# Plain attention: the maximum pair moves behind the block of sums on TensorE

**Profiler page.** The page is one execution under the profiler, slowest core; times in us unless marked ns, Lnnn a source line. Parts: engine busy times, 40 slices in busy tenths (PEclk is TensorE's granted clock), DMA queues, the critical chain, the costliest instruction groups (busy, mean ns, idle before and its releaser), DMA issues. The chain is left out here.

```text
span 2180.6 us, 33018 instructions
## 1 busy us (share of the span) xinstructions
PE 1715.1 (79%) x12968; PEld 647.7 (30%) x12968; DVE 1649.1 (76%) x2114; ACT 1480.9 (68%) x2167; POOL 293.6 (13%) x267
## 2 busy tenths in 40 slices
PE   5279999999999995675768888888888888643990
PEld 3012222222222221454322222222222222542760
DVE  4799999999999964997668888888888888661122
ACT  4148777877787785332469999999999999211220
POOL 3300000000000000441420000000000000027456
PEclk9579999999999997797889999999999999956995
DMA  4200010000000001001431111111111110003552
GB/s 141 90 2 23 30 36 27 24 24 34 35 24 23 27 2 78 1 0 37 167 129 53 44 46 55 57 56 50 44 49 56 56 56 3 4 13 102 162 145 76
DMA packets 75013, 113.45 MB, mean 52 GB/s; under 512 B 7600, under 2 KB 60794, under 8 KB 69744
## 3 DMA queue, kind: packets, MB, share of 16 engines
q1 hardware_dynamic: 70192, 99.06, 12.9%
q0 software_dynamic: 4672, 12.36, 1.7%
HBM read 77.68 MB, written 33.55 MB: 51 GB/s over the span
## 5 line engine op out<-in xcount | busy, mean ns | idle before, releaser
L1042 DVE TENSOR_REDUCE den<-exps 128x1 f32<-128x1024 f32 x512 | 603.4, 1215 | 124.7 <-ACT exps L1017 124.5
L757 ACT ACTIVATE probs<-psS 128x512 f32<-128x512 f32 x1024 | 556.4, 596 | 205.7 <-PE psS L661 204.2
L778 DVE TENSOR_REDUCE max_of_halves<-psM 128x2 f32<-128x1024 f32 x512 | 617.8, 1223 | 46.1 <-PE psM L630 16.9
L1017 ACT ACTIVATE exps<-cpsS 128x1024 f32<-128x1024 f32 x512 | 527.6, 1120 | 0.0
L949 PE MATMUL cpsS<-rotary_stack 128*128 128x512 bf16 x1024 | 298.5, 384 | 74.0 <-ACT exps L1017 64.9
L681 PE MATMUL psO<-probs,plain_v 128*9 128x256 f32 x4096 | 317.4, 382 | 4.9 <-issue 2.2
L1019 ACT ACTIVATE cprobs<-cpsS 128x1024 f32<-128x1024 f32 x256 | 286.9, 1121 | 5.7 <-PE cpsO L983 3.5
L630 PE MATMUL psM<-plain_top 64*128 64x512 bf16 x1024 | 212.3, 395 | 56.6 <-DVE max_of_halves L778 40.1
L932 PE MATMUL cpsS<-rotary_stack 128*128 128x512 bf16 (+3 forms) x768 | 194.9, 331 | 61.4 <-ACT cprobs L1019 49.7
L661 PE MATMUL psS<-plain_top 64*128 64x512 bf16 x1024 | 213.5, 388 | 7.4 <-issue 6.1
L661 PE MATMUL psS<-plain_rest 64*128 64x512 bf16 x1024 | 207.8, 378 | 0.0
(11 more groups left out here) (207 smaller groups left out, 1779.7 us busy)
## 6 DMA issues: line engine op xcount, KB each, us to landing
rotary_stack<-q_parts SPq DMA_DIRECT2D x48, 192.0 KB
rotary_stack<-k_parts SPq DMA_DIRECT2D x48, 192.0 KB
rotary_stack<-q_rot_parts SPq DMA_DIRECT2D x48, 192.0 KB
rotary_stack<-k_rot_parts SPq DMA_DIRECT2D x48, 192.0 KB
e_w<-in_L_ffn_w SPq DMA_DIRECT2D x32, 256.0 KB, 2.9
q_parts<-p_part SPq DMA_DIRECT2D x16, 384.0 KB, 4.4
k_parts<-p_part SPq DMA_DIRECT2D x16, 384.0 KB, 3.6
plain_top<-q_parts SPq DMA_DIRECT2D x64, 96.0 KB
```

The lines of the kernel that those rows point to most:

```text
L757: act.activation(pr[n % SLOTS_P][:, h, :], psS[u % RING][:, :], ACT.Exp, scale=SCALE).then_inc(s_e, 1)
L778: dve.tensor_reduce(mh[g % 2][:, :, hh, t, kh:kh + 1].rearrange("p e o -> p (e o)"), psM[n % 2][:, :, :], AX.X, ALU.max).then_inc(s_r, 1)
L1017: act.activation(ex[y % EX][:, :, :], psS[n % 3][:, :, :], ACT.Exp, scale=SCALE).then_inc(s_e, 1)
L1042: dve.tensor_reduce(den[:, at:at + 1], ex[y % EX][:, :, :], AX.XY, ALU.add).then_inc(s_ds, 1)
```

**Old kernel.**

| what | before |
|---|---|
| median of 3 runs | 2182.06 us (2181.8 to 2183.73) |
| profiled execution, time / span | 2182.4 / 2180.6 us |
| plain attention | about 130 to 845 us of the span |
| 600 to 700 us: PE / DVE / ACT busy | 97.55 / 92.23 / 79.39 us of 100 |
| granted TensorE clock there | 1.00 (of 2.4 GHz) |

**Task.**

```python
qkv = jnp.einsum('bnd,ed->bne', layernorm(x), W_qkv)
qkv = qkv.reshape(b, n, 16, 3, 8).transpose(3, 0, 2, 1, 4)
q, k, v = qkv[0], qkv[1], qkv[2]
A = jax.nn.softmax(jnp.einsum('bhnd,bhmd->bhnm', q, k) / sqrt(8), axis=-1)
x = x + jnp.einsum('bhnm,bhmd->bhnd', A, v).transpose(0, 2, 1, 3).reshape(b, n, 128)
```

**Change tried.** In each round the block of sums (`earlier`) is called ahead of the maximum pair (`next_pair`), in both rounds of a half. The turn of the maxima and the merge keep their place, directly ahead of the second round's scores.

```diff
                     two_scores(g, half, 0)
                     if half == 13 and g + 2 < G:
                         tops_of(g + 2)
+                    earlier(g, half, 0)
                     next_pair(g, half, 0)
-                    earlier(g, half, 0)
                     if half == MERGE_AT and g:
                         merge_turn(g - 1)
                     if half == 14 and g + 1 < G:
                         max_turn(g + 1)
                     two_scores(g, half, 2)
+                    earlier(g, half, 1)
                     next_pair(g, half, 1)
-                    earlier(g, half, 1)
```

**Predicted.** TensorE, nearly always busy at about 1.33 us a round, was taken to bound the attention. Losses of 8 and 6 us made about +14 us, with some for margins: 2197 us, 0.7% slower, range 2185 to 2209.

**Outcome.** Slower: a run takes 0.74% more time than it did.

The changed kernel takes 2197.56 us (median of 8 runs, 2195.49 to 2199.42), the kernel before 2181.68 us (8 runs): ratio 1.0074, 95% interval 1.0063 to 1.0085. The profiled execution took 2198.92 us with a span of 2197.1 us; its instruction count is unchanged at 33018.

What follows compares the result with a forecast made beforehand.

Steps and rivals of the forecast that it cites:

- two losses of 8 and 6 us: Later group starts, 15 x 0.55 = 8 us, and longer waits of blocks opening a half, 30 x 0.2 = 6 us.
- The undisturbed round stays as long as it was: Attention rounds on TensorE: same matmuls and same two shape switches, so about 1.33 us each, unchanged.
- the strongest way to a faster kernel: TensorE's rounds shrink as pair and scores follow without a gap: 0.04 us in some 480 rounds, 2177 us; chance of faster 0.10.
- The block that opens a half of the queries loses the pair that filled its wait: At 30 opening blocks, the pair's slot of about 0.2 us comes on top of the wait: 6 us.
- The start of the group is later by the block's slot: Last pair ahead of the turn starts 0.55 us later, delaying shift, transfer and next group's scores: 15 times, 8 us.
- Merges change by 2 us at most: At the merges, the block may reach its half's last exponential slightly earlier; change at most 2 us either way.
- the unexplained 1 us for margins: Whole kernel: "some for the margins", an allowance added to the +14 us without a stated cause.

**Why the prediction was right in its time and wrong in one step.**

The forecast was 2197 us, 0.7% slower, from two losses of 8 and 6 us. Measured: 2197.56 us, 15.9 us slower than the 2181.68 of the kernel before.

**The main cause** is that the maximum pairs (the matmuls of `next_pair`, whose results VectorE reduces to maxima) now reach VectorE later in each round. The shift of the next group's scores waits for the reductions of these pairs, and TensorE waits for the shift at the group's start. From the round with `max_turn` (the first of half 14) to the next group the stretch grew from 6.141 to 6.783 us, 14 times, 9.0 of the 16.1 us by which the attention got longer. With the turn of the maxima moved ahead of the pair, so that one reduction fewer stands ahead of the shift, the hold vanished and the kernel took 2180.59 us, with all pairs still behind their blocks of sums. The second cause is the block that opens a half of the queries, 6.2 us.

**The undisturbed round stays as long as it was: right.** Eight rounds with nothing special average 1.325 us before and after. Maximum pair and scores do follow each other more closely now (0.23 us from pair to scores in the round that was read), but the scores now meet the block, and that step takes 0.31 us, as the step from pair to block took 0.30 before. The Trainium skill, on the page "TensorEngine Tiling (Array Packing)", section "Key Properties", says that changing the tiling mode drains TensorE. The trace agrees as far as the longer step ahead of the block goes: 0.31 against 0.23 us. The change alters which neighbour stands at the switch, and not the number of switches. So the strongest way to a faster kernel, rounds shorter by 0.04 us, did not come about.

**The block that opens a half of the queries loses the pair that filled its wait, 30 x 0.2 us: right, with one place fewer.** It was 29 x 0.215 = 6.2 us. With the pairs put back ahead of the block in just those two rounds of a group the kernel took 2191.39 us, 6.2 us less. The Trainium skill, on the page "PSUM — Partial Sum Buffer", section "Engine vs sequencer instructions", has matmuls start and complete in program order; the trace agrees, since the pair was issued only after the waiting block, though VectorE had read the pair's bank 1.4 us earlier in the round that was read (the block's weights waited 0.6 us in the kernel before and about 0.8 after).

**The start of the group is later by the block's slot, because the one pair ahead of the turn is: the step that failed, not in its size but as the whole cause.** The prediction had the pair move back by the 0.55 us that a block takes on TensorE, 15 times, and took this one pair for all that the shift waits for. The late pair is indeed enough for the loss: with the three pairs ahead of it put back in front of their blocks, the opening rounds too, and this pair left late, the kernel took 2191.20 us, the time of the opening rounds alone, and the shift came 2.66 us behind the scores of its round, against 2.65 after the change and 2.01 before it. But it is not the only thing late. With that pair alone put back, the shift still came at 2.48 us, the kernel took 2193.38 us, and 0.17 of the 0.64 us at each group's start came back. VectorE reduces three pairs without a gap from the group's maxima to the shift, and the last pair of the group before those maxima; all of these were late, the maxima by 0.65 us. In the kernel before, that queue and the one pair were ready at nearly the same time (397.2 and 397.3 us in the group that was read), so the pair alone explained the shift's start, and the queue stood hidden beside it. With all four pairs early, and the opening rounds too, the kernel took 2183.63 us. The shift needs both.

**The term was mis-sized twice, and the errors partly cancelled.** It was 15 x 0.55 = 8 us; it is 14 x 0.642 = 9.0 us. The slot was too small by 0.09 us: the pair now starts 1.07 us behind the scores of its round, where it was 0.44. And the last group's start has no pair ahead of its turn, so one of the 15 did not move (1.77 us for its last interval before and after).

**Merges change by 2 us at most: right.** They lose 2.7 us and get back about 2 us.

That the time came out within 0.6 us is in part luck: the two losses were put at 14 us together and measured 15.2, and the unexplained 1 us for margins made up most of what was missing.

**What to carry to other kernels.**

On an engine that issues in program order, as TensorE did here with pair and block, work that is ready is worth most directly ahead of an instruction that will wait: move it behind, and the wait is paid in full (here 0.2 us at 29 places). Before undoing a late producer, look for a second input that arrives at the same time: the consumer follows the later one, and mending one of two nearly tied inputs returns little (here 0.17 of 0.64 us). A mean of busy time that shows no change per round does not show the few rounds, here 3 or 4 of 32, in which the order decides.

**What was unexpected.**

Moving the pairs delayed VectorE's whole series of reductions rather than one of them: the group's maxima, made three reductions ahead of the shift, already started 0.65 us later, measured from the scores of the round with `max_turn`. With a reduction of 1.22 us in a round of 1.325 us VectorE has only 0.1 us per round to catch up, and the 0.22 us for the group's maxima leave it with a queue just ahead of the shift.

One reduction out of the way of the shift was worth as much as the whole change cost: 17 us between 2197.56 and 2180.59 us. That the kernel before also has a hold of 0.41 us at the group's start suggests the same edit there; it was not tried.
